# Eleven units of the first graph product in three split products instead of one float32 product

## The chip, the cores and the metric

The kernel runs on one core of one Trainium2 chip. The metric is device time in microseconds: before the change the median of three runs is 605.19 us (605.14 to 605.33).

## The reference, cut to what matters

```python
# x: 4096 x 128, adj: 4096 x 4096, all float32
h = relu(layernorm(x))
d = adj.sum(axis=1) ** -0.5
x = x + ((adj * d[:, None] * d[None, :]) @ h) @ W.T         # first graph layer
h = relu(layernorm(x))
node = h @ W1                                               # 4096 x 16
mix = einsum('nk,nkf->nf', node, einsum('nc,kcf->nkf', h, W2))
x = x + relu(adj @ mix + node @ b)                          # second graph layer
```

The change is in the first `adj @ h`, the first product below.

## The kernel before, in words

The 4096 rows are 32 tiles of 128, the columns of the transposed adjacency 8 chunks of 512. For each tile `k` the features `feat[k]` are the normalized rows, scaled by `d` (ACT, L478). The first product adds `feat[k]` times the 128x512 piece of adjacency `(k, c)` into PSUM bank `total[c]`, for the seven chunks `c` = 0 to 6 at a time; the eighth chunk follows later, between the products with W2 (`last_chunk`, L998). One float32 product stands in the trace as two MATMULs, each with a weight load of its own.

Tiles come in groups of four, and the order of the eight groups is called places: places 0 to 6 are tiles `k` = 0 to 27 (L949), place 7 is `k` = 28 to 31 (L1049), there chunk by chunk, each chunk being complete at its end (`s_done`). The features of a place need its row degrees: DVE sums four pieces per column group (`column_sum`, L730 to L737) and the strips of adjacency (`add_strip`, L720); PE adds over the partitions with eight one-column products (`row_sums`, L924); DVE and ACT make the inverse root and the coefficients (`degrees`, L747 to L754; L503); ACT writes the four tiles of features. The row sums of place `p`+1 are issued inside the last tile of place `p`, after its chunk 1, so that five chunks of matmuls stand behind them.

Adjacency lies in SBUF in two forms: units (4 tiles x 512 columns, 1 MB, in 13 slots) and strips (pieces of one tile's row, in a ring). SP issues their loads in one written order: `load_panel(q)` (L341) brings the units of column group `q`, `load_strip` (L327) waits until PE and DVE are through with what lay there, `load_last_rows` (L347) brings three units of place 7, and `load_last_units` (L360) the units of the eighth chunk. Panel 7 and the last rows wait for the end of place 5.

W2 is loaded by a DMA that ACT issues at the start of place 5 (L514), split by ACT into a high part (`w2_hi`, L520) and by DVE into a low part (`split_w2`, L769). `three` (L941 to L943) is the product of two operands split in this way, in three fp32r products: high by high, high by low, low by high. It is used for the W2 products and, in another order, for the second graph product.

In place 7 PE alternates the chunks with what starts the next stage: `y_product(0)` after chunk 1, `y_product(1)` after chunk 3 (L936), the transposes after chunk 5 (L962), then `last_chunk` and `nodes` (L972, L973). ACT and DVE carry the finished banks out of PSUM between (`leave_psum`) and prepare the first two groups (`prep_x1`, `prep_var`, `prep_ln`, `normed`).

Of the kernel before, what the change touches and what calls it, by code (L numbers as in the profile page):

```python
# [5 lines left out]
P = 128  # L6
ALU = mybir.AluOpType
# [40 lines left out]

LAST_UNITS = [(1, 5), (5, 5), (3, 7), (4, 7), (7, 7), (0, 8), (2, 8), (6, 8)]
E = 3  # L50


FIRST = 4
# [7 lines left out]
def two_graph_layers(nc, x_in, adj, adj_t, w_t, w1, w2, b, out):  # L61
    N, F = x_in.shape
    K = w1.shape[1]
    T = N // P
# [14 lines left out]
    with ExitStack() as ctx:  # L79
        def sb(name, shape, dtype=F32):  # L80
            return ctx.enter_context(nc.sbuf_tensor(name, shape, dtype))

        def sem(name):
            return ctx.enter_context(nc.semaphore(name))

        def alloc(stack, name, shape, dtype=F32):
            return stack.enter_context(nc.sbuf_tensor(name, shape, dtype))
# [29 lines left out]

        with ExitStack() as early:
            slots = alloc(early, "slots", [P, 13, UJ * CH])
        units = sb("units", [P, NU * UJ * CH])  # L120
        mixed_hi = sb("mixed_hi", [P, N], F32R)
        mixed_lo = sb("mixed_lo", [P, N], F32R)
# [7 lines left out]

        with ExitStack() as early:
            strips = alloc(early, "strips", [P, TR, CH])
        prods = sb("prods", [P, G, 2 * KQ * F])
        accs = sb("accs", [P, G, KQ * F])
        with ExitStack() as early:
# [17 lines left out]
        with ExitStack() as early:  # L153
            part = alloc(early, "part", [P, NM * CH])
            near = alloc(early, "near", [P, 2 * CH])
            col_sum = alloc(early, "col_sum", [P, CH])
        prop_t = sb("prop_t", [P, N])
        node_t = prop_t[0:K, :]
        prop_g = sb("prop_g", [P, CH])
# [32 lines left out]
        s_root = sem("root_ready")  # L192
        s_coef = sem("coefficients_ready")
        s_feat = sem("features_ready")
        s_step = sem("step_multiplied")
        s_done = sem("chunk_complete")
        s_v = sem("vector_steps")
# [110 lines left out]
        def far_of(q, t):  # L308
            n = far_width(q)
            return slot_run(FAR_SLOT[q], NC - 1 - (q + E))[:, t * n:(t + 1) * n]  # L310

        @block.sync
        def _(sp):
            def load_natural(k):
# [73 lines left out]

            sp.wait_ge(s_natsum, 4 * G)
            for q in range(4, NC):  # L390
                sp.wait_ge(s_step, (q - 1) * G)
                load_panel(q)
                if q == 4:
                    load_x(2)
                if q < NM:
                    load_strips(q * G, (q + 1) * G)
                else:
                    load_last_rows()
                load_last_units(q - 1)
            sp.wait_ge(s_step, NM * G)  # L400
            load_last_units(NM)
            sp.wait_ge(s_done, NM - E - 1)
            load_last_units(NC)
# [60 lines left out]
        def _(act):  # L464
# [28 lines left out]
            act.wait_ge(s_w, 48)  # L493
            for dst in (w1_hi, w1_both):
                nc.scalar.activation(dst[:, 0:K], w1_raw[:, :], ACT.Copy).then_inc(s_w1, 1)
            for q in range(1, NC):
                if q in FAR_SLOT:
                    act.wait_ge(s_far[q - 1], 16)
                    for t in range(G):
                        nc.scalar.activation(far_of(q, t), far_of(q, t), ACT.Copy,  # L500
                                             accum_out=natsum[:, q, t:t + 1]).then_inc(s_natsum, 1)
                act.wait_ge(s_rows, q)
                nc.scalar.activation(root[:, q * G:(q + 1) * G], rows[:, q * G:(q + 1) * G], ACT.Sqrt,  # L503
                                     bias=zero[:, 0:1]).then_inc(s_root, 1)
                act.wait_ge(s_coef, G + q)
                for t in range(G):
                    features(q * G + t, q % 2)
                if q == 4:
                    std_x(2)
                if q == E + 2:  # L510

                    act.wait_ge(s_step, LATE)
                    act.wait_ge(s_strip_added, LATE)
                    act.dma_start(w2_raw[:, :].rearrange("c (k f) -> c k f", f=F),  # L514
                                  w2.rearrange("k c f -> c k f")).then_inc(s_w, 16)
                if q == E + 3:
                    act.wait_ge(s_w, 64)
                    for b_ in range(Q):
                        cols = slice(b_ * CH, (b_ + 1) * CH)
                        nc.scalar.activation(w2_hi[:, cols], w2_raw[:, cols], ACT.Copy).then_inc(s_w2, 1)  # L520

            def leave_psum(c):
                act.wait_ge(s_done, c + 1)
                nc.scalar.activation(prop_t[:, c * CH:(c + 1) * CH], total[c][:, :], ACT.Copy).then_inc(s_evac, 1)
# [9 lines left out]
            def std(g):  # L534
                act.wait_ge(s_var2, g + 1)
                nc.scalar.activation(tmp[:, 0, 0:G], tmp[:, 4, 0:G], ACT.Sqrt, bias=zero[:, 0:1]).then_inc(s_std2, 1)
# [66 lines left out]

            act.wait_ge(s_done, 1)
            nc.scalar.activation(prop_g[:, :], total[0][:, :], ACT.Copy).then_inc(s_pg, 1)
            act.wait_ge(s_done, 2)
            act.wait_ge(s_y, 1)
            nc.scalar.activation(prop_g[:, :], total[1][:, :], ACT.Copy).then_inc(s_pg, 1)
            leave_psum(2)
            std(0)  # L610
            normed(0, first=True)
            leave_psum(4)
            high_part(0, 0, slot_used=False)
# [47 lines left out]
        def _(dve):  # L661
# [103 lines left out]
            def split_w2():  # L765
                dve.wait_ge(s_w2, Q)
                for q in range(Q):
                    cols = slice(q * CH, (q + 1) * CH)
                    nc.vector.tensor_tensor(w2_lo[:, cols], w2_raw[:, cols], w2_hi[:, cols].bitcast(F32),  # L769
                                            ALU.subtract).then_inc(s_w2_lo, 1)  # L770

            dve.wait_ge(s_w1, 2)
            for dst in (w1_lo[:, 0:K], w1_both[:, K:2 * K]):
                nc.vector.tensor_tensor(dst, w1_raw[:, :], w1_hi[:, 0:K].bitcast(F32),
                                        ALU.subtract).then_inc(s_w1_lo, 1)
            for q in range(1, NC):
                column_sum(q)
                degrees(q)
                if q < NM:
                    for k in range(q * G, (q + 1) * G):  # L780
                        add_strip(k)
                if q == 4:
                    stats_x(2)
                    scales_x(2)
            split_w2()

            def leave_psum(c):
                dve.wait_ge(s_done, c + 1)
                nc.vector.tensor_copy(prop_t[:, c * CH:(c + 1) * CH], total[c][:, :]).then_inc(s_evacv, 1)
# [82 lines left out]

            prep_x1(0, v)
            prep_var(0, v)
            leave_psum(3)
            prep_ln(0, v)
            leave_psum(5)
            prep_x1(1, v)
            prep_lo(0, 0)
# [38 lines left out]
        def _(pe):  # L918
# [20 lines left out]
            def three(dst, left, right, first=True, last=True):  # L939
# [2 lines left out]
                nc.tensor.matmul(dst, lh, rl, start=False, stop=False)  # L942
                return nc.tensor.matmul(dst, ll, rh, start=False, stop=last)  # L943

            for k in range(NM * G):
                pe.wait_ge(s_feat, k + 1)
                pe.wait_ge(s_ring[k % RS], ring_landed(k))
                for c in range(NM):
                    ins = nc.tensor.matmul(total[c][:, :], feat[:, k, :], chunk_of(k, c), start=k == 0, stop=False)  # L949
                    if k % G == G - 1 and k // G + 1 > E and c == 1:  # L950
                        row_sums(k // G + 1)
                ins.then_inc(s_step, 1)

                if k % G == G - 1 and k // G + 1 <= E:
                    row_sums(k // G + 1)

            def transposes(g, first=False):
                if not first:
# [85 lines left out]

            pe.wait_ge(s_feat, T)
            pe.wait_ge(s_last_rows, 16 * (NM - E - 1))
            for c in range(NM):
                for k in range(NM * G, T):
                    ins = nc.tensor.matmul(total[c][:, :], feat[:, k, :], chunk_of(k, c), start=False, stop=k == T - 1)  # L1049
                ins.then_inc(s_done, 1)  # L1050
                if c == 1:
                    y_product(0, first=True)
                if c == 3:
                    y_product(1, node_used=False)
                if c == 5:
                    pe.wait_ge(s_pg, 2)
                    transposes(0, first=True)
# [66 lines left out]
```

## Time and profile before

| | |
|---|---|
| span of the profiled execution | 605.1 us |
| device time of that execution | 606.84 us |
| median of the runs | 605.19 us |
| PE busy | 544.7 us, 90% of the span |
| DVE busy | 414.0 us, 68% |
| ACT busy | 277.4 us, 46% |
| POOL busy | 100.0 us, 17% |
| mean DMA rate over the span | 241 GB/s |
| share of PE in the chain that ended last | 75% |

Busy times are shares of one profiled execution. PE is busy without a gap from 150 us to about 300 us; the gaps lie before that. The first product ends near 265 us, the W2 products near 410 us, the rest is the second graph product.

### The profile page before, as it was taken

How to read it: one execution, taken by the hardware profiler on the slowest of the kernel's cores; microseconds unless marked ns; L12 is line 12 of the kernel's file. 1: busy time of each engine (PE TensorE's matmuls, PEld its weight loads, DVE VectorE, ACT ScalarE, POOL GpSimd, SP SyncE). 2: the span in 40 equal slices, each digit the busy share in tenths (PEclk: the TensorE clock that was granted, in tenths of full speed). 3: DMA queues.
4: the chain of work that ended last, by engine and by line, in shares of the span. 5: the costliest groups of instructions: out<-in, count | busy, mean ns of one | idle time of the engine just before them, and what ended most of it. 6: DMA issues, size and time to landing. Idle time of an engine off the chain costs nothing.

```text
span 605.1 us, 6464 instructions
## 1 busy us (share of the span) xinstructions
PE 544.7 (90%) x1952; PEld 348.4 (58%) x1952; DVE 414.0 (68%) x750; ACT 277.4 (46%) x489; POOL 100.0 (17%) x115
## 2 busy tenths in 40 slices
PE   0954396989999999999999999898999999999997
PEld 0321242444444444557777777676787787777875
DVE  2545767959694314237678888869777877877875
ACT  4254120200101011225667668777666666666663
POOL 0000000000000000004455656789000000000000
PEclk9978599898999999999999999999999999999999
DMA  8999989999396686810000000007999999999931
GB/s 352 399 425 398 420 299 413 391 371 381 132 345 201 216 292 219 312 62 1 1 2 1 1 1 1 2 1 227 357 356 358 385 345 376 359 356 381 359 134 35
DMA packets 62044, 146.19 MB, mean 242 GB/s; under 512 B 2480, under 2 KB 8768, under 8 KB 59456
## 3 DMA queue, kind: packets, MB, share of 16 engines
q1 hardware_dynamic: 56944, 142.61, 63.8%
q10 hardware_dynamic: 5072, 3.23, 1.8%
q8 instruction: 14, 0.23, 0.1%
q14 instruction: 14, 0.11, 0.1%
HBM read 143.74 MB, written 2.10 MB: 241 GB/s over the span
## 4 chain that ended last, share of the span: by engine, by line
PE 75%; DVE 8%; DMA 8%; SPq 5%; ACT 2%; issue 2%; DVEq 0%; ACTq 0%
PE ps L949 22%; PE ps L1013 18%; PE ps L1019 10%; DMA slots<-adj_t 5%; SPq L341 4%; PE ps L1049 4%; PE ps L998 4%; PE ps L941 4%; PE ps L943 4%; PE ps L942 4%; DMA slots<-adj 3%; DVE accs L842 2%; DVE adj_lo L852 1%; PE ps L1005 1%; PE ps L936 1%
## 5 line engine op out<-in xcount | busy, mean ns | idle before, releaser
L852 DVE TENSOR_TENSOR adj_lo<-units,adj_hi 128x2048 fp32r<-128x2048 f32 x64 | 149.1, 2333 | 37.0 <-ACT adj_hi L576 37.0
L576 ACT ACTIVATE adj_hi<-units 128x2048 fp32r<-128x2048 f32 x64 | 122.8, 1922 | 61.8 <-PE ps L1019 61.8
L949 PE MATMUL ps<-strips,feat 128*128 128x512 f32 x248 | 117.5, 620 | 24.1 <-ACT feat L478 24.1
L1013 PE MATMUL ps<-adj_hi,mixed_hi 128*128 128x512 f32 x256 | 101.4, 396 | 1.2 <-ACT adj_hi L576 1.2
L949 PEld LDWEIGHTS ps<-strips,feat 128*128 128x128 f32 x248 | 49.7, 202 | 89.3 <-issue 77.3
L1013 PE MATMUL ps<-adj_hi,mixed_lo 128*128 128x512 f32 x256 | 99.9, 390 | 0.0
L430 POOL TENSOR_TENSOR accs<-accs,prods 128x512 f32<-128x512 f32 x32 | 45.4, 1418 | 318.0 <-DVE accs L842 317.7
L565 ACT ACTIVATE prods<-ps,node 128x128 f32<-128x128 f32 x256 | 69.7, 385 | 33.1 <-PE ps L943 25.6
L949 PE MATMUL ps<-slots,feat 128*128 128x512 f32 x144 | 72.2, 637 | 7.5 <-ACT feat L478 7.5
L1019 PE MATMUL ps<-adj_lo,mixed_hi 128*128 128x512 f32 x256 | 70.8, 398 | 1.3 <-DVE adj_lo L852 1.3
L720 DVE TENSOR_TENSOR part<-part,strips 128x3072 f32<-128x3072 f32 (+6 forms) x27 | 60.3, 2232 | 12.6 <-DMA strips<-adj_t 11.0
L503 ACT ACTIVATE root<-rows,zero 128x4 f32<-128x4 f32 x7 | 2.1, 297 | 123.2 <-DVE rows L747 75.2
L1013 PEld LDWEIGHTS ps<-adj_hi,mixed_hi 128*128 128x128 f32 x256 | 48.1, 188 | 17.4 <-issue 6.1
L941 PE MATMUL ps<-w_hi,h_hi 128*128 128x512 f32 x128 | 53.9, 421 | 3.9 <-DVE accs L842 3.9
L1019 PEld LDWEIGHTS ps<-adj_lo,mixed_hi 128*128 128x128 f32 x256 | 45.6, 188 | 16.4 <-DVE adj_lo L852 7.5
L1013 PEld LDWEIGHTS ps<-adj_hi,mixed_lo 128*128 128x128 f32 x256 | 48.1, 188 | 9.7
L949 PEld LDWEIGHTS ps<-slots,feat 128*128 128x128 f32 x144 | 28.3, 201 | 40.5 <-issue 32.5
L842 DVE SCALAR_TENSOR_TENSOR accs<-ps,node,prods 128x128 f32<-128x128 f32 x128 | 36.0, 344 | 22.0 <-PE ps L943 12.5
L943 PE MATMUL ps<-w_hi,h_lo 128*128 128x512 f32 x128 | 50.2, 392 | 0.0
L942 PE MATMUL ps<-w_lo,h_hi 128*128 128x512 f32 x128 | 50.0, 391 | 0.0
L842 DVE SCALAR_TENSOR_TENSOR accs<-ps,node,accs 128x128 f32<-128x128 f32 x128 | 35.8, 343 | 0.4
L941 PEld LDWEIGHTS ps<-w_hi,h_hi 128*128 128x128 f32 x128 | 24.1, 188 | 11.9 <-DVE accs L842 6.0
(103 smaller groups left out, 520.9 us busy)
## 6 DMA issues: line engine op xcount, KB each, us to landing
units<-adj_t SPq DMA_DIRECT2D x64, 1024.0 KB, 7.0
slots<-adj_t SPq DMA_DIRECT2D x25, 1024.0 KB, 13.1
slots<-adj SPq DMA_DIRECT2D x5, 2048.0 KB, 18.0
strips<-adj_t SPq DMA_DIRECT2D x4, 1792.0 KB, 16.8
strips<-adj_t SPq DMA_DIRECT2D x4, 1536.0 KB, 16.0
strips<-adj_t SPq DMA_DIRECT2D x4, 1280.0 KB, 14.5
strips<-adj_t SPq DMA_DIRECT2D x4, 1024.0 KB, 9.5
strips<-adj_t SPq DMA_DIRECT2D x8, 512.0 KB, 4.3
```

The costliest lines, as they stand in the source:

```text
L430: step.inc(nc.gpsimd.tensor_tensor(a, a, p[:, CH:2 * CH], ALU.add))
L565: ins = nc.scalar.activation(prods[:, t, k * F:(k + 1) * F], mix_bank(q, t)[:, kk * F:(kk + 1) * F], ACT.Copy, scale=node[:, par, t * K + ...
L576: nc.scalar.activation(adj_hi[u % 2][:, :], unit[u], ACT.Copy).then_inc(s_hi, 1)
L720: nc.vector.tensor_tensor(dst, dst, strip_ahead(k), ALU.add).then_inc(s_strip_added, 1)
L842: ins = nc.vector.scalar_tensor_tensor(out=acc, in0=mix_bank(q, t)[:, kk * F:(kk + 1) * F], scalar=node[:, par, t * K + k:t * K + k + 1], ...
L852: nc.vector.tensor_tensor(adj_lo[u % 2][:, :], unit[u], adj_hi[u % 2][:, :].bitcast(F32), ALU.subtract).then_inc(s_lo, 1)
L941: nc.tensor.matmul(dst, lh, rh, start=first, stop=False)
L942: nc.tensor.matmul(dst, lh, rl, start=False, stop=False)
L943: return nc.tensor.matmul(dst, ll, rh, start=False, stop=last)
L949: ins = nc.tensor.matmul(total[c][:, :], feat[:, k, :], chunk_of(k, c), start=k == 0, stop=False)
L1013: nc.tensor.matmul(out_bank[h][:, :], m, adj_hi[u % 2][:, j * CH:(j + 1) * CH], start=False, stop=False)
L1019: ins = nc.tensor.matmul(out_bank[h][:, :], tile(mixed_hi, u * UJ + j), adj_lo[u % 2][:, j * CH:(j + 1) * CH], start=False, stop=(u == NU ...
```

## The change

A unit is cut into two halves of two tiles (128x1024). Of place 5 the units of chunks 2, 3, 4 are treated so, of place 6 chunks 2 to 5, of place 7 chunks 3 to 6: eleven units, 22 halves, 44 pieces `(k, c)`. ACT copies a half to fp32r (the high part, in the freed part of the strip buffer), DVE writes half minus high part over the half (the low part), and the four tiles of features of the place are split likewise. PE leaves these pieces out of its float32 loop and multiplies the halves by `three` behind the place's last strip, each half raising `s_half`. The row sums of the next place move from the last tile into the row of halves, ahead of the last three. Panel 7 and the last rows now wait for `s_half` of place 5, the last units of place 8 for that of place 6. A high part whose buffer is used again waits until the half in it has been multiplied. The load of W2 moves from the start of place 5 behind the high part of half 11 (in place 6), its split into place 7; `degrees(7)` on DVE stands behind the low parts of place 6.

```diff
+W2_AT = 11
...
+CUT = {5: (2, 3, 4), 6: (2, 3, 4, 5), 7: (3, 4, 5, 6)}
+HALVES = [(_p, _c, _j) for _p in CUT for _c in CUT[_p] for _j in range(2)]
+HIGH_AT = [12, 14, 16, 18, 20, 12] + [18, 20, 14, 16, 12, 14, 16, 12] + [0, 2, 4, 6, 8, 10, 0, 2]
...
+        def halves_of(p):
...
+        def half_unit(n):
+            p, c, j = HALVES[n]
+            return slots[:, UNIT_SLOT[p, c + 1], j * 2 * CH:(j + 1) * 2 * CH]
+        def half_low(n):
+            p, c, j = HALVES[n]
+            return slots_r[UNIT_SLOT[p, c + 1]][:, j * 2 * CH:(j + 1) * 2 * CH]
+        def half_high(n):
+            return pairs_r[HIGH_AT[n] // 2]
+        def half_used(n):
+            return max([m + 1 for m in range(n) if HIGH_AT[m] == HIGH_AT[n]], default=0)
...
         @block.sync
...
             for q in range(4, NC):
-                sp.wait_ge(s_step, (q - 1) * G)
+                if q < NM:
+                    sp.wait_ge(s_step, (q - 1) * G)
+                else:
+                    sp.wait_ge(s_half, halves_of(q - 2)[1])
                 load_panel(q)
...
-            sp.wait_ge(s_step, NM * G)
+            sp.wait_ge(s_half, halves_of(NM - 1)[1])
             load_last_units(NM)
...
+            def features_high(q):
+                act.wait_ge(s_feat, (q + 1) * G)
+                nc.scalar.activation(feat_split(q)[0],
+                                     feat[:, q * G:(q + 1) * G, :].rearrange("p t f -> p (t f)"),
+                                     ACT.Copy).then_inc(s_feat_hi, 1)
+            def half_high_part(n):
+                used = half_used(n)
+                if used > halves_of(NM)[0]:
+                    act.wait_ge(s_done, HALVES[used - 1][1] + 1)
+                elif used > 0:
+                    act.wait_ge(s_half, used)
+                nc.scalar.activation(half_high(n)[:, :], half_unit(n), ACT.Copy).then_inc(s_half_hi, 1)
...
-                if q == E + 2:
+                if q not in CUT:
+                    continue
+                features_high(q)
+                first, end = halves_of(q)
+                if q == NM - 2:
                     act.wait_ge(s_step, LATE)
                     act.wait_ge(s_strip_added, LATE)
-                    act.dma_start(w2_raw[:, :].rearrange("c (k f) -> c k f", f=F),
-                                  w2.rearrange("k c f -> c k f")).then_inc(s_w, 16)
-                if q == E + 3:
-                    act.wait_ge(s_w, 64)
-                    for b_ in range(Q):
-                        cols = slice(b_ * CH, (b_ + 1) * CH)
-                        nc.scalar.activation(w2_hi[:, cols], w2_raw[:, cols], ACT.Copy).then_inc(s_w2, 1)
+                if q == NM:
+                    act.wait_ge(s_step, NM * G)
+                    act.wait_ge(s_strip_added, NM * G)
+                    end = first + 2
+                for n in range(first, end):
+                    half_high_part(n)
+                    if n == W2_AT:
+                        act.wait_ge(s_half, first + 2)
+                        act.dma_start(w2_raw[:, :].rearrange("c (k f) -> c k f", f=F),
+                                      w2.rearrange("k c f -> c k f")).then_inc(s_w, 16)
...
             act.wait_ge(s_done, 1)
             nc.scalar.activation(prop_g[:, :], total[0][:, :], ACT.Copy).then_inc(s_pg, 1)
+            first = halves_of(NM)[0]
+            for n in range(first + 2, first + 4):
+                half_high_part(n)
+            act.wait_ge(s_w, 64)
+            act.wait_ge(s_half, halves_of(NM - 1)[1])
+            for b_ in range(Q):
+                cols = slice(b_ * CH, (b_ + 1) * CH)
+                nc.scalar.activation(w2_hi[:, cols], w2_raw[:, cols], ACT.Copy).then_inc(s_w2, 1)
             act.wait_ge(s_done, 2)
             act.wait_ge(s_y, 1)
             nc.scalar.activation(prop_g[:, :], total[1][:, :], ACT.Copy).then_inc(s_pg, 1)
+            for n in range(first + 4, first + 6):
+                half_high_part(n)
+            std(0)
             leave_psum(2)
-            std(0)
+            for n in range(first + 6, first + 8):
+                half_high_part(n)
             normed(0, first=True)
             leave_psum(4)
...
+            def features_low(q):
+                dve.wait_ge(s_feat_hi, q - NM + 3)
+                high, low = feat_split(q)
+                nc.vector.tensor_tensor(low, feat[:, q * G:(q + 1) * G, :].rearrange("p t f -> p (t f)"),
+                                        high.bitcast(F32), ALU.subtract).then_inc(s_feat_lo, 1)
+            def half_low_parts(a, b_):
+                for n in range(a, b_):
+                    dve.wait_ge(s_half_hi, n + 1)
+                    nc.vector.tensor_tensor(half_low(n), half_unit(n), half_high(n)[:, :].bitcast(F32),
+                                            ALU.subtract).then_inc(s_half_lo, 1)
...
-            split_w2()
+            column_sum(NM - 2)
+            for q in range(NM - 2, NM):
+                first, end = halves_of(q)
+                degrees(q)
+                for k in range(q * G, (q + 1) * G):
+                    add_strip(k)
+                    if k == q * G + 1:
+                        features_low(q)
+                half_low_parts(first, first + 5)
+                column_sum(q + 1)
+                half_low_parts(first + 5, end)
+            degrees(NM)
+            features_low(NM)
+            first = halves_of(NM)[0]
+            half_low_parts(first, first + 4)
...
             prep_x1(0, v)
             prep_var(0, v)
+            half_low_parts(first + 4, first + 6)
             leave_psum(3)
             prep_ln(0, v)
+            half_low_parts(first + 6, first + 8)
+            split_w2()
             leave_psum(5)
...
+            def multiply_half(n, done=False):
+                p, c, j = HALVES[n]
+                high, low = feat_split(p)
+                pe.wait_ge(s_feat_lo, p - NM + 3)
+                pe.wait_ge(s_half_lo, n + 1)
+                for i in range(2):
+                    t, cols = 2 * j + i, slice(i * CH, (i + 1) * CH)
+                    ins = three(total[c][:, :], (tile(high, t), tile(low, t)),
+                                (half_high(n)[:, cols], half_low(n)[:, cols]),
+                                first=False, last=done and i == 1)
+                return ins
...
             for k in range(NM * G):
                 pe.wait_ge(s_feat, k + 1)
                 pe.wait_ge(s_ring[k % RS], ring_landed(k))
+                p = k // G
+                last = k % G == G - 1
                 for c in range(NM):
+                    if c in CUT.get(p, ()):
+                        continue
                     ins = nc.tensor.matmul(total[c][:, :], feat[:, k, :], chunk_of(k, c), start=k == 0, stop=False)
-                    if k % G == G - 1 and k // G + 1 > E and c == 1:
-                        row_sums(k // G + 1)
+                    if last and p not in CUT and p + 1 > E and c == 1:
+                        row_sums(p + 1)
                 ins.then_inc(s_step, 1)
...
-                if k % G == G - 1 and k // G + 1 <= E:
-                    row_sums(k // G + 1)
+                if last and p + 1 <= E:
+                    row_sums(p + 1)
+                if last and p in CUT:
+                    first, end = halves_of(p)
+                    for n in range(first, end):
+                        multiply_half(n).then_inc(s_half, 1)
+                        if n == end - 4:
+                            row_sums(p + 1)
...
+            half = halves_of(NM)[0]
             for c in range(NM):
-                for k in range(NM * G, T):
-                    ins = nc.tensor.matmul(total[c][:, :], feat[:, k, :], chunk_of(k, c), start=False, stop=k == T - 1)
-                ins.then_inc(s_done, 1)
+                if c in CUT[NM]:
+                    multiply_half(half)
+                    multiply_half(half + 1, done=True).then_inc(s_done, 1)
+                    half += 2
+                else:
+                    for k in range(NM * G, T):
+                        ins = nc.tensor.matmul(total[c][:, :], feat[:, k, :], chunk_of(k, c), start=False,
+                                               stop=k == T - 1)
+                    ins.then_inc(s_done, 1)
```

## Rows read from the trace of the kernel before

**Rows 1.** Chain of waits, 0 to 300 us: start us, us, what.
```profile
135.64 22.80 PE ps L949 x46
...
183.37 0.79 PE ps L924 x8
184.16 24.14 PE ps L949 x56
...
238.41 6.87 PE ps L1049 x16
...
275.02 0.23 PE ps L941
...
277.79 1.72 PE ps L998 x4
...
285.54 0.23 PE ps L942
...
288.73 1.72 PE ps L998 x4
```

**Rows 2.** What PE waited for in the whole run: us, times, longest.
```profile
PE ps L949 <- ACT feat L478: 31.7, 7, 15.1
...
PE ps L941 <- DVE accs L842: 3.9, 5, 2.4
```

**Rows 3.** Groups of instructions by form, 0 to 300 us: busy us, mean ns | idle before.
```profile
L949 PEld LDWEIGHTS ps<-strips,feat 128*128 128x128 f32 x248 | 49.7, 202 | 89.3 <-issue 77.3 <-ACT feat L478 12.0
...
L941 PEld LDWEIGHTS ps<-w_hi,h_hi 128*128 128x128 f32 x24 | 4.5, 189 | 1.1 <-issue 0.2
...
L732 DVE TENSOR_TENSOR near<-near,slots 128x1024 f32<-128x1024 f32 x15 | 18.4, 1225 | 10.0 <-DMA slots<-adj_t 9.8
...
L737 DVE TENSOR_TENSOR col_sum<-near,part 128x512 f32<-128x512 f32 x7 | 4.8, 693 | 0.2
...
L500 ACT ACTIVATE slots<-slots 128x1024 f32<-128x1024 f32 x4 | 4.2, 1045 | 6.6 <-DMA slots<-adj 6.6
...
L520 ACT ACTIVATE w_hi<-w_raw 128x512 fp32r<-128x512 f32 x4 | 2.2, 612 | 0.0
```

**Rows 4.** Instructions of DVE in order of time, 150 to 275 us.
```profile
186.00 5.21 DVE L720 TENSOR_TENSOR part<-part,strips 128x1024 f32<-128x1024 f32 x4
...
200.45 1.23 DVE L732 TENSOR_TENSOR near<-near,slots 128x1024 f32<-128x1024 f32 x1 [5.11 <-DMA slots<-adj_t]
...
226.87 1.23 DVE L730 TENSOR_TENSOR near<-slots 128x1024 f32<-128x1024 f32 x1 [7.41 <-DMA slots<-adj_t]
...
234.04 0.16 DVE L747 COPY rows<-ps 128x4 f32<-128x4 f32 x1 [4.50 <-PE ps L924]
```

**Rows 5.** DMAs that SP issued, in order of time, 140 to 275 us.
```profile
188.59 0.93 SPq L341 DMA_DIRECT2D slots<-adj_t  x2
...
215.38 1.09 SPq L341 DMA_DIRECT2D slots<-adj_t  x1
```

**Rows 6.** Instructions of ACT and its queue in order of time, 150 to 275 us.
```profile
188.65 0.85 ACTq L514 DMA_DIRECT2D w_raw<-w  x1
...
235.98 1.65 ACT L478 ACTIVATE feat<-xs,coef 128x128 f32<-128x128 f32 x4 [1.44 <-DVE coef L754]
```

**Rows 7.** DMA issues: KB each, us to landing (first row 180 to 262 us, second whole run).
```profile
w_raw<-w ACTq DMA_DIRECT2D x1, 0.5 KB, 11.4
...
slots<-adj SPq DMA_DIRECT2D x1, 3072.0 KB, 28.8
```

**Rows 8.** Instructions of PE in order of time, with the idle time before.
```profile
24.18 6.28 PE L949 MATMUL ps<-strips,feat 128*128 128x512 f32 x14 [1.18 <-ACT feat L478]
...
135.64 1.22 PE L949 MATMUL ps<-slots,feat 128*128 128x512 f32 x1 [2.52 <-ACT feat L478]
```

**Rows 9.** Stretches: length, busy us of PE, PEld, DVE, ACT, POOL, clock, DMA share, GB/s.
```profile
24.00:26.00 2.00, 1.82 (x4) 0.87 (x5) 2.00 (x1) 0.13 (x1) 0.00 (x0) 1.00 1.09 330
...
134.50:136.00 1.50, 0.36 (x1) 0.36 (x2) 1.43 (x4) 0.90 (x3) 0.00 (x0) 0.50 0.96 333
```

More of the change, by code:

```diff
@@ L119, in two_graph_layers @@
             slots = alloc(early, "slots", [P, 13, UJ * CH])
+        with ExitStack() as early:
+            slots_r = [alloc(early, f"slot_r{i}", [P, UJ * CH], F32R) for i in range(13)]
         units = sb("units", [P, NU * UJ * CH])
@@ L132, in two_graph_layers @@
             strips = alloc(early, "strips", [P, TR, CH])
+        with ExitStack() as early:
+            pairs_r = [alloc(early, f"pair_r{i}", [P, 2 * CH], F32R) for i in range(TR // 2)]
         prods = sb("prods", [P, G, 2 * KQ * F])
@@ L156, in two_graph_layers @@
             col_sum = alloc(early, "col_sum", [P, CH])
+        with ExitStack() as early:
+            part_r = alloc(early, "part_r", [P, NM * CH], F32R)
+            near_r = alloc(early, "near_r", [P, 2 * CH], F32R)
         prop_t = sb("prop_t", [P, N])
@@ L194, in two_graph_layers @@
         s_feat = sem("features_ready")
+        s_feat_hi = sem("split_features_high_ready")
+        s_feat_lo = sem("split_features_low_ready")
+        s_half_hi = sem("half_unit_high_ready")
+        s_half_lo = sem("half_unit_low_ready")
+        s_half = sem("half_unit_multiplied")
         s_step = sem("step_multiplied")
@@ L310, in far_of, with feat_split @@
             return slot_run(FAR_SLOT[q], NC - 1 - (q + E))[:, t * n:(t + 1) * n]
+        def halves_of(p):
+            mine = [n for n, h in enumerate(HALVES) if h[0] == p]
+            return mine[0], mine[-1] + 1
+        def half_unit(n):
[8 more added lines that the diff above has]
+            return max([m + 1 for m in range(n) if HIGH_AT[m] == HIGH_AT[n]], default=0)
+        def feat_split(p):
+            a, b_ = {5: (0, 2), 6: (3, 4), 7: (1, None)}[p]
+            low = near_r[:, 0:CH] if b_ is None else part_r[:, b_ * CH:(b_ + 1) * CH]
+            return part_r[:, a * CH:(a + 1) * CH], low
         @block.sync
@@ L775, in _ @@
                                         ALU.subtract).then_inc(s_w1_lo, 1)
-            for q in range(1, NC):
+            def features_low(q):
[8 more added lines that the diff above has]
+                                            ALU.subtract).then_inc(s_half_lo, 1)
+            for q in range(1, NM - 2):
                 column_sum(q)
                 degrees(q)
-                if q < NM:
-                    for k in range(q * G, (q + 1) * G):
-                        add_strip(k)
+                for k in range(q * G, (q + 1) * G):
+                    add_strip(k)
                 if q == 4:
@@ L784, in _ @@
                     scales_x(2)
-            split_w2()
+            column_sum(NM - 2)
+            for q in range(NM - 2, NM):
+                first, end = halves_of(q)
+                degrees(q)
+                for k in range(q * G, (q + 1) * G):
+                    add_strip(k)
+                    if k == q * G + 1:
[7 more added lines that the diff above has]
+            half_low_parts(first, first + 4)
             def leave_psum(c):
```

## The prediction

> **What bounds the kernel now.** I read the chain of waits first. Up to about 136 us it hops between DMA, DVE, ACT and PE; from 135.64 us on it is PE alone through the rest of the first product, float32 products with eight row sums between them [rows 1]. Then I read what PE waited for: its waits for features (31.7 us) lie before 136 us, and only 3.9 us of waiting stand behind the W2 products [rows 2]. So in places 5 to 7 each microsecond of PE is one of the whole, as long as the other engines keep ahead of it. Third, the instructions of DVE, SP and ACT in order of time, for where DVE waits for data and how long the chain from row sums to features is; their rows stand at the steps below.
>
> **The price of a piece (k, c).** In 24.14 us PE starts 56 float32 passes [rows 1]: 0.431 us each, two for a piece, 0.862 us. The split products of the W2 stage are three for a piece. From 275.02 to 277.79 there are 12 of them, 0.231 us each; from 285.54 to 288.73 14, 0.228 us [rows 1]. I take 0.229, so 0.687 a piece and 0.175 us less than now. With 44 pieces that is 44 x 0.175 = 7.7 us less work for PE (7.5 to 8.1 by the two stretches). Both kinds load weights for each pass, in 189 to 202 ns [rows 3], and both prices contain that load. Turning from float32 to fp32r costs nothing that the rows show: the stretch from 275.02 begins right behind float32 products.
>
> **The clockwork of place 5.** Place 5 begins behind the row sums of 183.37 (0.79 us) and ten passes (4.31): 188.5 us. Its 16 float32 pieces take 13.8 us, so PE asks for the first half at 202.3 and needs 6 x 0.687 = 4.12 us for three halves, 1.374 each. ACT's copy of a half is a 128x1024 operation, 1.045 us, DVE's difference 1.225 us; the feature splits are 128x512, 0.61 us on ACT and about 0.7 on DVE [rows 3]. ACT starts on the halves at 188.6 and has five by 194. DVE ends the strips at 191.2 now [rows 4], 191.9 with the feature split; five low parts at 1.25 us: 198.1; the column sum for place 6 (three operations of 1.225, two of 0.7, about 5.1 us with their waits): 203.3. PE wants it at 202.3 + 4.1 = 206.4. Three microseconds of cover. The unit that it waits for in the trace of before is first read at 200.45 [rows 4], 11.9 us after its issue [rows 5]; even then the sum ends at 204.4. Behind these row sums come three halves, 4.1 us. The chain from row sums to four tiles of features is 3.6 us (234.04 to 235.98 + 1.65) [rows 4, 6], and PE needs only the first tile when place 6 begins: hidden. If the cover goes, its lateness is paid one to one.
>
> The DMA that loaded W2 ran beside that panel, 11.4 us to landing [rows 7], and is now elsewhere. The Trainium skill (DMA: Bandwidth & Descriptors, Issuing engines are not separate DMA queues) says that what ACT and SP issue runs on the same DMA engines and interleaves; the late panel agrees, and by that rule W2 now takes its share from place 7's loads instead: the fourth rival below.
>
> **The seam between places 6 and 7.** Place 6 starts at 202.3 + 8.2 + 0.8 + 0.1 = 211.4; 12 float32 pieces (10.3) and five halves (6.9) end at T = 228.6. Panel 7 is issued at 211.5; in the trace of before it was read 11.5 us after issue, behind two other units [rows 4, 5], which gives 223, and the column sum ends at 225.6 at the latest: in time for T. Then the row sums (0.8) and three halves (4.1): PE ends place 6 at T + 5.0 with 0.1 for the turn.
> But the chain now starts late. Halves 11, 12, 13 reuse buffers, so their high parts wait for halves 8, 9, 10 on PE, with 0.17 us for a result to leave the array (a pass of 0.39 us every 0.23 in the trace). High 11 runs from T - 2.6 to T - 1.5. Behind it ACT issues the W2 DMA, 0.85 us [rows 6] and some 0.05; high 12 ends at T + 0.5, high 13 at T + 1.5. Low 13 ends at T + 2.8, and only then does DVE turn to `degrees(7)`. Plus the chain of 3.6: all four tiles of features, which chunk 0 of place 7 waits for, at T + 6.4. PE stands still for 1.4 us, and I take 1.5 with the start of a matmul. Before, this cover was enough (features at 237.6, place 7 at 238.4). Bounds: without the DMA issue in ACT's row it is 1.0; with another 0.9 us of ACT's queue, 2.4. Behind the DMA issue and the waits on ACT queue the root and the features of place 7, behind low 13 on DVE the degrees, and PE waits for both.
>
> **Place 7.** Let S be its start, 235.1 (before 238.4). ACT makes highs 14 and 15 before S + 2.7, copies chunk 0 at S + 4.2, highs 16 and 17 to 6.3, W2's high part (4 x 0.612) to 8.6 if W2 has landed (issued about 227, plus 11.4 [rows 7]: S + 3.5), copies chunk 1 to 9.2, highs 18 and 19 to 11.3. DVE has low 17 at 7.6, low 19 at 13.7. PE wants halves 16 at S + 14.9 and 18 at S + 17.7: at least 4 us ahead. Highs 20 and 21 wait for chunk 3 (S + 14.3), low 21 ends at S + 18.7, wanted from S + 20.9. W2's low part, moved behind it, ends at S + 21.3; then come `leave_psum(5)` and `prep_x1(1)` to 23.2, the difference for `nodes` to 23.9, wanted at S + 27.1. All hidden, by 2 to 7 us. The moves of `std(0)`, SP's two waits and the feature split lie in the same cover. The 2.8 us that place 7 saves (16 x 0.175) are in the 7.7. What follows moves forward as a whole: PE waits only 3.9 us behind the products there [rows 2], and its loads hang on DVE steps that move too.
>
> **The sum.** -7.7 + 0.1 + 1.5 = -6.1 us. The profiled execution took 606.84 us (span 605.1 and 1.7 around it), 1.65 above the median of 605.19; taken from the median that is 599.1 us. Its own range is 598.2 to 600.4 (7.5 to 8.1 saved, 1.0 to 2.4 lost).
>
> **Rivals.**
> 1. No stall at the seam: ACT and DVE are a little earlier than I count, or features come in time. Then 605.19 - 7.6 = 597.6. For it: the shortfall is 1.4 us out of a chain of nine steps. Against: each step is a measured duration, and the order is fixed. Chance 0.08.
> 2. The stall drops the clock. After 2.52 us of waiting, with one-column products before, the granted clock was 0.50 (1.2 GHz) [rows 8, 9], and 46 passes took 22.80 us, 3.0 us more than at 0.431 [rows 1]. After 1.18 us it stayed at 1.00 [rows 8, 9]. The forecast's 1.5 us lies nearer the second. Time 599.1 + 3.0 = 602.1. Chance 0.12. The Trainium skill (TensorE: Matmul & The Clock Gate, Why this matters for your kernels) advises against gaps longer than the one that fell here; by it this rival could not happen, and the row contradicts it.
> 3. The row sums of place 6 or 7 come late, since five low parts now stand before each column sum on DVE. Against: 3 us of cover in both places. It costs 1 to 3 us: about 601. Chance 0.09.
> 4. Slower: W2 lands late. It now travels with place 7's last rows and the last units, and ACT's row has its copy behind the wait: chunk 1's copy, highs 18 to 21 and the normalization stand behind it. ACT's place for it is S + 6.4, the cover about 4.5 us, so each microsecond past S + 10.9 is one of the whole. It ends slower than 606.4 from S + 18.2 on (10.9 + 6.1 + 1.2), 253 us, some 26 us after its issue. The nearest row is 11.4, but a 3 MB load landed after 28.8 us [rows 7]. At 28.8 it lands at 256, S + 21: 609. Chance 0.04.
> 5. The split does not pay: the products run at 0.287 us or more here (0.862 / 3), because ACT and DVE write the same memory. Then 605.2 + 1.5 = 606.7. Against: the W2 stage runs at 0.23 with both engines busy. Chance 0.03.
>
> **How the numbers follow.** Forecast 0.64, rivals 0.08, 0.12, 0.09, 0.04, 0.03. The range 597.4 to 602.3 takes in the forecast and rivals 1 and 2 and most of 3. A measurement here tells 0.2% (1.2 us) from no change: faster below 604.0 holds the forecast, rivals 1 to 3 save a tail of the third (0.91), the same 0.04, slower 0.05.
>
> **What would show it.** Right: float32 and split products in places 5 to 7 at 0.431 and 0.229 us from start to start; the row sums of place 6 and 7 without a wait on PE; one wait of PE for `feat` of 1 to 2.4 us at about 233.6, clock 1.00 behind it; `nodes` some 6 us earlier. Wrong: a wait of PE for the low parts or for the column sum, a clock of 0.5 after 234, W2's copy on ACT waiting for a DMA, or an end that gives back what the first product gained.

## The result, and the profile after

The changed kernel took 597.42 us (median of 4 executions, 596.62 to 601.24), the kernel before 605.16 us beside it (604.16 to 605.33): a ratio of 0.9868, 95% interval 0.983 to 0.9906. On 605.19 that is 597.2 us, 8.0 us less where 6.1 were forecast, and just below the range's end of 597.4. The profiled execution gained less, 606.84 to 601.24. That spread is the first thing to explain.

Two profiles of different executions are best compared between two marks that both have: the row sums of place 5, which begin before anything that the change moves, and the first product of the eighth chunk, behind everything that it moves. The chain of waits of the kernel before has the first at 183.37 [rows 1], the second here:

```profile
264.67 3.43 PE ps L998 x8
```

The same chain (start us, us, what) of the changed kernel follows. L1038 are the row sums, L1079 and L1191 the float32 products, L1055 is the first of the three split products, L1134 the eighth chunk:

```profile
133.38 0.80 PE ps L1038 x8
...
136.67 22.76 PE ps L1079 x46
159.43 0.79 PE ps L1038 x8
...
184.35 0.79 PE ps L1038 x8
...
203.27 0.23 PE ps L1055
...
207.40 0.79 PE ps L1038 x8
208.19 0.35 PE ps L1055
...
229.59 1.07 ACT pair_r L559
230.68 1.23 DVE slot_r L871
...
232.01 0.30 ACT root L568
...
233.75 1.66 ACT feat L529 x4
235.44 7.13 PE ps L1191 x16
...
259.23 3.43 PE ps L1134 x8
```

Between the marks lie 81.30 us before and 74.88 after: 6.42 us gained. In front of them the changed kernel is 1.0 us slower, behind them 0.2 faster. At 229.59 the chain leaves PE for the seam between places 6 and 7: high part 13, its low part, degrees, features, and PE again at 235.44. There PE waits, the only time in these places (us, times, longest):

```profile
PE ps L1191 <- ACT feat L529: 0.9, 1, 0.9
```

The clock held behind it (stretch, then the columns of [rows 9]):

```profile
234.00:236.00 2.00, 1.14 (x5) 0.47 (x4) 0.00 (x0) 1.97 (x6) 0.00 (x0) 1.00 0.18 37
```

ACT at the seam, in order of time:

```profile
226.87 1.06 ACT L559 ACTIVATE pair_r<-slots 128x1024 fp32r<-128x1024 f32 x1 [9.66 <-PE ps L1057]
226.87 0.02 ACT L592 MOVE_SHAPE w_raw<-w  x1
226.93 0.85 ACTq L592 DMA_DIRECT2D w_raw<-w  x1
228.22 1.06 ACT L559 ACTIVATE pair_r<-slots 128x1024 fp32r<-128x1024 f32 x1 [0.30 <-PE ps L1057]
229.59 1.06 ACT L559 ACTIVATE pair_r<-slots 128x1024 fp32r<-128x1024 f32 x1 [0.30 <-PE ps L1057]
```

The W2 load is issued while high part 11 runs, and highs 12 and 13 start when PE frees their buffers, not when ACT's queue does. The rest of DVE's clockwork, in order of time, answers to [rows 4]:

```profile
192.53 5.76 DVE L871 TENSOR_TENSOR slot_r<-slots,pair_r 128x1024 fp32r<-128x1024 f32 x5
198.21 1.22 DVE L815 TENSOR_TENSOR near<-slots 128x1024 f32<-128x1024 f32 x1
...
202.71 0.69 DVE L822 TENSOR_TENSOR col_sum<-near,part 128x512 f32<-128x512 f32 x1
...
220.19 1.22 DVE L815 TENSOR_TENSOR near<-slots 128x1024 f32<-128x1024 f32 x1
...
227.96 3.94 DVE L871 TENSOR_TENSOR slot_r<-slots,pair_r 128x1024 fp32r<-128x1024 f32 x3 [5.10 <-ACT pair_r L559]
231.82 0.15 DVE L832 COPY rows<-ps 128x4 f32<-128x4 f32 x1
```

Neither column sum waits for data any more. The first is ready at 203.4 (202.71 + 0.69), four microseconds before PE takes it.

### The profile page after: what moved, and what is told of

The parts are those of the page before. It is cut to its first block, busy times and chain, and to the rows that moved or that the text cites. A ratio compares the mean times of both kernels' runs of the same rounds, so it can differ in the third digit from the quotient of the medians.

```text
span 599.5 us, 6626 instructions
## 1 busy us (share of the span) xinstructions
PE 539.0 (90%) x1996; PEld 357.6 (60%) x1996; DVE 441.1 (74%) x775; ACT 300.9 (50%) x514; POOL 100.0 (17%) x115
## 4 chain that ended last, share of the span: by engine, by line
PE 73%; DVE 9%; DMA 8%; SPq 5%; ACT 3%; issue 2%; DVEq 0%; ACTq 0%
PE ps L1149 19%; PE ps L1079 18%; PE ps L1155 10%; PE ps L1055 5%; PE ps L1057 5%; PE ps L1056 5%; DMA slots<-adj_t 5%; SPq L389 4%; PE ps L1134 4%; DMA slots<-adj 3%; DVE accs L953 2%; PE ps L1191 2%; DVE adj_lo L963 2%; PE ps L1141 1%; PE ps L1050 1%
## 5 line engine op out<-in xcount | busy, mean ns | idle before, releaser
L1079 PE MATMUL ps<-strips,feat 128*128 128x512 f32 x248 | 118.0, 625 | 23.5 <-ACT feat L529 23.4
L1079 PEld LDWEIGHTS ps<-strips,feat 128*128 128x128 f32 x248 | 50.0, 203 | 88.9 <-issue 77.9
L1055 PE MATMUL ps<-w_hi,h_hi 128*128 128x512 f32 x128 | 53.8, 420 | 3.8 <-DVE accs L953 3.8
L1079 PE MATMUL ps<-slots,feat 128*128 128x512 f32 x88 | 47.2, 663 | 7.5 <-ACT feat L529 7.5
L1079 PEld LDWEIGHTS ps<-slots,feat 128*128 128x128 f32 x88 | 17.8, 208 | 28.1 <-issue 20.1
L559 ACT ACTIVATE pair_r<-slots 128x1024 fp32r<-128x1024 f32 x22 | 21.9, 1047 | 22.9 <-PE ps L1057 22.7
```

The lines of the kernel that those rows point to most:

```text
L1055: nc.tensor.matmul(dst, lh, rh, start=first, stop=False)
```

## The experiments

Theory A: between the marks the change is worth 6.4 us in every execution; what the timed medians show beyond or below that is the first 184 us (the head), where the granted clock falls or holds differently in each execution of either kernel. Theory B: the timed executions gain more in places 5 to 7 than the profiled one.

All profiles in one table (us; the two marks and the span give the three parts):

| kernel | up to the first mark | between the marks | behind | span |
|---|---|---|---|---|
| before | 183.4 | 81.30 | 340.4 | 605.1 |
| changed | 184.4 | 74.88 | 340.3 | 599.5 |
| e1, changed again | 184.7 | 74.87 | 340.2 | 599.7 |
| e2, early row sums | 184.8 | 74.37 | 340.2 | 599.4 |
| e3, before, filled | 178.3 | 81.30 | 342.0 | 601.6 |
| e4, changed, filled | 177.2 | 74.84 | 340.2 | 592.2 |
| e5, before, fuller | 175.8 | 81.30 | 340.4 | 597.5 |
| e6, changed, fuller | 177.5 | 74.84 | 340.2 | 592.6 |
| e7, fuller and early | 175.7 | 73.79 | 340.1 | 589.6 |
| e8, two products | 185.4 | 68.37 | 340.2 | 594.0 |
| e9, W2 last | 180.4 | 74.87 | 340.2 | 595.4 |
| e10, four products | 179.9 | 83.68 | 341.5 | 605.1 |

Between the marks each kernel repeats to 0.04 us. The part up to the first mark, the same work in the changed kernel, e1 and e9, takes 184.4, 184.7 and 180.4 us. Two profiles are over a microsecond longer behind the second mark, e3 and e10, and both show the clock falling behind one wait in the W2 stage (see e3). So the head is the largest place of the scatter, but not the only one, as theory A has it.

**e1: the same kernel again.** No edit.

> The changed kernel once more, nothing altered. Theory A (the head): from the start of place 3 on the change is worth 6.6 us (profiles: 469.5 us before, 462.8 after), and what the timed median gained beyond that (7.7) comes from the first 137 us, where the granted clock falls at other moments in each execution. Then the spans scatter by some 4 us and go with the mean granted clock (594.8 at 0.974, 599.5 at 0.960 so far), and the part behind the start of place 3 is again 462.8 +- 0.3 in the profile. Theory B (the seam): the timed executions don't have the 0.86 us stall between places 6 and 7 nor the clock that goes with it; then the times sit at about 596.7 whatever the clock, and a profile without that stall turns up.

600.95 us (599.88 to 602.26, 6 executions) against 606.15 (603.71 to 608.58, 14): ratio 0.9911, 0.9879 to 0.9943. The part between the marks is the same to 0.01 us. Now the gain is 5.2 us, where the first timing gave 7.7. The spans go with the mean clock, if loosely: 598.1 at 0.964 and 599.7 at 0.960, but also 598.6 at 0.966; the kernel before 601.9 at 0.974, 606.5 at 0.961. A least-squares fit of span on mean clock and kernel, over the 10 executions of the changed kernel in the first timing and e1 and the 14 of the kernel before in e1, gives 0.38 us for 0.001 of clock and 6.5 us (standard error 0.3) for the change, and leaves 0.8 us of scatter. That is theory A; B expected times of about 596.7 us whatever the clock.

**e2: the seam mended, first way.**

```diff
-                        if n == end - 4:
+                        if n == (end - 4 if p == NM - 2 else first):
                             row_sums(p + 1)
...
                 column_sum(q + 1)
+                if q == NM - 1:
+                    degrees(NM)
                 half_low_parts(first + 5, end)
-            degrees(NM)
```

ACT's root and features of place 7 move ahead of highs 11 to 13 likewise.

> The row sums of place 7 move from behind half 10 to behind half 6 of place 6; DVE's degrees(7) moves ahead of the last three low parts of place 6, ACT's root and features of place 7 ahead of the last three high parts. If the stall at the seam is the chain buffer reuse - high part - low part - degrees - features, it is gone: no wait of PE for features behind place 6, and 0.86 us less behind the start of place 3 (462.0 instead of 462.8); the time 0.9 us below that of the changed kernel. If the stall came from something else that reaches place 7 (the last rows, the panel), PE still waits about 0.9 us. If the moved chain gets in the way of the halves, PE waits for a low part in place 6.

The wait for features is gone, so it was this chain. But 0.51 us came of it, not 0.86: PE now waits once for a low part, because the features keep ACT until 228.97 and high 11 is late.

```profile
PE ps L1063 <- DVE slot_r L878: 0.4, 1, 0.4
```

The time, 601.19 us (597.98 to 603.26), can't show half a microsecond.

**e3 and e4: the head's gaps filled, in both kernels.**

```diff
+            def keep_warm(n):
+                for _ in range(n):
+                    nc.tensor.matmul(total[0][0:P - K, :], w1_hi[:, K:P].bitcast(F32), xs[:, 28 * P:32 * P],
+                                     start=False, stop=False)
             for k in range(NM * G):
+                if k == 2:
+                    keep_warm(6)
...
+                    keep_warm((12, 3, 0)[p])
                     row_sums(p + 1)
+                    keep_warm(2)
```

> The kernel before, with products by zero weights (they add zeros to bank 0) on PE in the gaps of the head: 6 before tile 2, 12 before the row sums of place 1, 3 before those of place 2, and 2 behind each of the three. If the granted clock falls in the head because PE stands still, it now stays at 1.00 there in nearly all executions, the scatter of the times shrinks to some tenths, and the kernel gets 2 to 6 us faster (a fall before place 3 costs 3.0 us, one before place 2 some 3, where data were not what was waited for). If zeros don't hold the clock, or the gaps are longer than the filling, the time is within 1 us of before.

> The changed kernel with the same filling as the run on the kernel before. Theory A: against that run it is faster by 6.6 us (6.2 to 7.0), the worth of the change without the head's clock. Theory B: by 7.5 us or more.

602.84 us (601.1 to 603.42) and 595.8 us (594.03 to 596.95): 7.0 us apart, the upper end of what theory A expected, and 3.3 and 5.2 us below the same kernels unfilled beside them. Place 3's 46 passes took 20.01 us instead of 22.8 in both, with the clock at 1.00 (first e3, then e4):

```profile
133.38 20.01 PE ps L956 x46
132.28 20.01 PE ps L1086 x46
```

The expected shrinking of the scatter failed: both stood in clusters, e3 near 599.5 at a mean clock of 0.991 and near 601.3 at 0.988. The profile of e3 is of the second cluster and shows where: behind PE's wait of 2.38 us in the W2 stage, at 376.9 to 379.3, the clock falls (same columns as above):

```profile
376.00:378.00 2.00, 0.90 (x4) 0.40 (x3) 1.54 (x8) 2.00 (x9) 1.73 (x3) 1.00 0.00 0
378.00:380.00 2.00, 0.73 (x2) 0.63 (x3) 2.00 (x9) 1.36 (x4) 0.70 (x1) 0.89 0.00 0
380.00:382.00 2.00, 2.00 (x6) 1.52 (x5) 1.38 (x5) 0.00 (x0) 1.77 (x3) 0.50 0.02 4
```

The kernel before has the same wait, of 2.37 us up to 384.33, and its clock held:

```profile
384.00:386.00 2.00, 1.67 (x7) 1.41 (x8) 1.98 (x9) 0.42 (x2) 1.57 (x2) 1.00 0.02 4
```

e10 shows the fall once more, behind a wait of 2.50 us up to 383.27, and it is e10 that takes 341.5 us behind the second mark:

```profile
380.00:385.00 5.00, 2.50 (x8) 1.74 (x7) 3.74 (x16) 3.22 (x11) 3.29 (x4) 0.77 0.00 2
```

Nine profiles have this wait, at 2.4 to 2.5 us; in the other seven the clock held.

**e5 and e6: fuller filling, that wait too.** The edit against e3 and e4; the two products in the wait have weights other than zero, and their result is not used.

```diff
-                    keep_warm(6)
+                    keep_warm(7)
-                    keep_warm((12, 3, 0)[p])
+                    keep_warm((16, 3, 0)[p])
...
+                    if g == NC - 2 and t == 0 and q == Q - 1:
+                        pe.wait_ge(s_node_t, g + 1)
+                        for _ in range(2):
+                            nc.tensor.matmul(ps_t[:, :], w_ts[:, :], prop_g[:, :], start=True, stop=True)
```

> The kernel before with more filling: 7 zero products before tile 2, 16 before the row sums of place 1, and two products into a bank that is free then in the 2.4 us wait of the W2 stage (group 6, tile 0). In the run with less filling the executions stood in two clusters, 599.5 us at a mean clock of 0.991 and 601.4 at 0.988, and the profile of a slow one shows the clock at 0.50 to 0.76 behind that 2.4 us wait. Theory A (what scatters is the clock behind PE's waits): no fall is left but those of the first 45 us, the mean clock is 0.993 or more in every execution, and the times lie within 1 us of each other, about 599. Theory B: the scatter of some 2 us stays although the clock doesn't.

> The changed kernel with the same fuller filling. Theory A: 6.4 us below the kernel before with the same filling (the worth of places 5 to 7 in all profiles so far: 81.30 to 74.87 us from the row sums of place 5 to the eighth chunk), within 0.4 us, so some 592.7 us, and a scatter of under 1 us. If the change also earns something elsewhere, 7.4 us or more.

The kernel before: 599.34 us, five of six executions within 0.7 us, all at 0.995 or 0.997, the sixth 600.85 at 0.993. All within 1 us were expected; unfilled, beside it, eleven executions spread over 5.4 us. So most of its scatter was the clock behind those gaps. The changed kernel: 593.91 us (592.44 to 595.25, clocks 0.992 to 0.997), a spread of 2.8 us where under 1 was expected. The difference of the two, 5.4 us, is also less than the expected 6.4: between the marks it is 6.46 us in the two profiles, but the head of e6's profiled execution was 1.7 us longer, its clock 0.66 from 45 to 55 us where e5 had 0.83. A fall that the filling didn't reach is left.

**e7: the seam mended, second way, with the fuller filling.** The edit against e6; on ACT the features of place 7 move ahead of highs 11 to 13, as in e2.

```diff
+                        if p == NM - 1 and n == first:
+                            row_sums(p + 1)
                         multiply_half(n).then_inc(s_half, 1)
-                        if n == end - 4:
+                        if p == NM - 2 and n == end - 4:
                             row_sums(p + 1)
...
-                half_low_parts(first, first + 5)
+                ahead = first + (5 if q == NM - 2 else 4)
+                half_low_parts(first, ahead)
                 column_sum(q + 1)
+                if q == NM - 1:
+                    half_low_parts(ahead, first + 5)
+                    degrees(NM)
                 half_low_parts(first + 5, end)
-            degrees(NM)
```

> The changed kernel with the fuller filling and the seam mended in a second way: row sums of place 7 ahead of all halves of place 6, DVE's column sum for them ahead of the fifth low part, degrees of place 7 behind it, ACT's features of place 7 ahead of the last three high parts. The first way took the 0.86 us wait away but put 0.37 us before a low part in its place, because the features came 1.4 us later on ACT than they do here. Expected: no wait of PE in places 5 to 7 over 0.2 us, 74.0 us from the row sums of place 5 to the eighth chunk (74.87 now, 74.37 the first way), and 0.9 us below the changed kernel with the same filling.

No wait of PE in places 5 to 7, 73.79 us between the marks, 1.05 less than e6: the wait of 0.86 and the slow restart behind it. 591.7 us (591.43 to 592.43), ratio 0.977 to the unfilled kernel before (0.9736 to 0.9804): the fastest of all that were run. Of its 2.2 us on e6 only the 1.05 is the seam; the profiled head is 1.8 us shorter than e6's.

**e8 and e10: two and four products for a piece.** e8 leaves out low features by high half; e10 adds low by low. The edit is e10's. Each ran once, 595.77 and 606.93 us, so only the stretch between the marks is read.

```diff
+                    nc.tensor.matmul(total[c][:, :], tile(low, t), half_low(n)[:, cols], start=False, stop=False)
                     ins = three(total[c][:, :], (tile(high, t), tile(low, t)),
```

> The changed kernel without the third product of each of the 44 pieces (low features by high half is left out). If PE alone set the pace, places 5 to 7 would be 44 x 0.2295 = 10.1 us shorter. By the seam as I now read it, the halves then come every 0.92 us, faster than ACT and DVE pass on the three reused buffers (1.06 and 1.23 us): the last low part ends at T + 3.1 (T the end of half 10), the features are there at T + 6.7, PE ends place 6 at T + 4.1 and waits 2.6 us. So 8 us shorter (66.9 instead of 74.87 us from the row sums of place 5 to the eighth chunk), with a wait for features of 2.2 to 2.8 us; about 3 us less of that gain if the clock falls behind such a wait. If the seam was set by something that is bound to PE's own pace, the wait stays at 0.9.

> The changed kernel with a fourth product for each of the 44 pieces (low by low). 44 more products at 0.2295 us are 10.1 us if PE alone sets the pace. By the seam as I read it, the three halves behind half 10 now take 5.5 us instead of 4.1 and cover the chain to the features, so the wait of 0.86 us and the restart behind it (0.26) go: 9.0 us more, 83.9 from the row sums of place 5 to the eighth chunk, and no wait for features there. If the halves are paced by ACT or DVE, the fourth product is partly free: under 82.

e10: 8.8 us more (83.68), 9.0 expected, and the first chunks of place 7 run in 6.87 us with no wait for features:

```profile
236.49 6.87 PE ps L1192 x16
...
263.61 3.43 PE ps L1135 x8
```

PE sets the pace of the halves, and a longer tail behind half 10 covers the seam. e8: 6.5 us less, 8.0 expected without a fall of the clock and 5 with one. The wait came at 2.23 us, and the clock did fall behind it, so that the next 16 passes took 8.83 us instead of 6.87:

```profile
PE ps L1191 <- ACT feat L529: 2.2, 1, 2.2
```

```profile
231.97 8.83 PE ps L1191 x16
```

```profile
228.00:230.00 2.00, 1.74 (x7) 0.84 (x5) 1.46 (x8) 0.30 (x1) 0.00 (x0) 1.00 0.80 230
230.00:232.00 2.00, 0.03 (x1) 0.04 (x1) 0.20 (x2) 1.70 (x5) 0.00 (x0) 1.00 0.59 112
232.00:234.00 2.00, 2.00 (x3) 0.97 (x4) 1.14 (x2) 2.00 (x3) 0.00 (x0) 0.52 0.96 359
234.00:236.00 2.00, 2.00 (x4) 0.73 (x4) 1.92 (x2) 0.47 (x1) 0.00 (x0) 0.62 1.05 400
```

**e9: the W2 load behind high 13.** `W2_AT = 13` for 11.

> The changed kernel with the W2 load issued behind high part 13 instead of 11, so that nothing of it stands between the three high parts. The prediction charged its issue with 0.9 us of ACT's row; by that the features of place 7 would now come some 0.5 us earlier and PE's wait at the seam fall from 0.86 to about 0.4 us. As I read the trace of the changed kernel, ACT issues it while high part 11 is still running, so it costs nothing: the wait stays at 0.86, and places 5 to 7 at 74.87 us from the row sums of place 5 to the eighth chunk.

The wait of PE at the seam and the part between the marks are unchanged:

```profile
PE ps L1191 <- ACT feat L529: 0.9, 1, 0.9
```

So the issue cost nothing in ACT's row. This execution (597.17 us, one run) also shows the head by itself. Its 2.5 us wait behind the row sums of place 3 left the clock at 1.00, and its span is 595.4 us with nothing different between the marks or behind them:

```profile
132.11 0.80 PE ps L1038 x8
135.41 20.01 PE ps L1079 x46
155.42 0.79 PE ps L1038 x8
156.21 24.14 PE ps L1079 x56
180.35 0.79 PE ps L1038 x8
```

In the first profile of the changed kernel the same stretch, row sums to row sums, took 26.05 us (133.38 to 159.43); here 23.31. That is 2.7 of the 4.0 us by which this head is shorter.

## Why the prediction was right or wrong

- **What bounds the kernel; the price of a piece.** Right. From 203.27 to 207.40 18 split products took 4.13 us, 0.229 each; e10 moves with the number of products, e8 up to its stall. The bounds of the sum were added up wrongly: the two stretches of the W2 stage give 7.5 to 7.9 us, not 8.1, and the upper end of the forecast's own range is 600.2, not 600.4. Neither bears on the miss.
- **Place 5.** Right. The column sum ended at 203.4, the row sums took it at 207.4, and PE waited for nothing. Worked out were 203.3 and 206.4 in the times of the kernel before, whose place 5 began 1.0 us earlier.
- **The seam.** Right in its mechanism, wrong in one term. The order of the chain is as foretold, high 13 to features. But the W2 issue was charged to ACT's row with 0.9 us and ran beside high 11 (the rows of ACT above; e9 agrees). The wait was 0.86 us, not 1.4, and near the 1.0 that was worked out without the issue. With the restart behind it (16 passes in 7.13 us, before 6.87 [rows 1]) the seam cost 1.1 us instead of 1.5. The turns from row sums back to split products cost a bit more than the 0.1 allowed: two first products that took some 0.1 us longer each (0.35 instead of 0.23 us).
- **Place 7, W2.** Right: nothing there waits. W2 landed 6.3 us after its issue instead of 11.4 [rows 7], and not beside place 7's loads, as the prediction had it: of the 562 packets that moved from 226 to 236 us 528 were its own. The Trainium skill (DMA: Bandwidth & Descriptors, Issuing engines are not separate DMA queues) has the transfers of all issuers interleave on the same DMA engines; the panel of place 6 (two units, median 6.7 us to landing instead of 8.4) and W2, each faster once they no longer ran side by side, agree.
- **The sum.** 6.42 us between the marks against 6.1: the seam and the turns account for 0.2 of the difference. Over the first timing and the series of e1 and e5, the kernel before has a mean of 605.93 us (29 executions) and the changed one 599.83 (10, none of them from e5's series): 6.1 us, standard error 0.7.
- **What failed: "taken from the median" and "a measurement here tells 0.2% (1.2 us) from no change".** The forecast was set on a median of three executions that lay within 0.2 us of each other, and the range held the change's own unknowns alone: the clock in the head, which falls or holds anew in each execution, was put at nothing. The profiled execution, 1.65 us above them, was the sign that was read as a constant to be subtracted. The kernel before scatters from 603.35 to 608.79 us, the changed one from 596.62 to 602.26; four executions gave a gain of 7.7, the next six 5.2. Two of the first four had a mean clock of 0.974, higher than any of the next six (0.960 to 0.966). The medians of those four and those six lie 3.5 us apart, so the range needed some 2 us more on each side (an estimate from these two medians). Of the 1.9 us that the first timing showed beyond the forecast, 0.3 belong to the change. The rest was the luck of which executions were timed, and in e1 it fell the other way; for the two fast ones, of which there is no trace, this rests on their mean clock and the fit.
- **The rivals.** 1: no, the stall is there in each profile of the changed kernel as it stands, though 597.4 is near its 597.6: a time that matched for another reason. 2: not at 0.86 us; it came true in e8, at 2.23 us. The Trainium skill (TensorE: Matmul & The Clock Gate, Why this matters for your kernels) warns of longer gaps than that; here waits of 2.2 to 2.5 us were enough, in some executions. 3 to 5: nothing in the traces; the row sums waited for no column sum, W2 was there in time, the split products ran at 0.229 us.

Left open: what decides, in one execution, whether the clock falls behind a wait of 2.4 us. The Trainium skill (TensorE: Matmul & The Clock Gate, What's actually happening) says that the count of slow matmuls of one kernel differs from run to run, with where in the clock's own rhythm it starts; the profiles agree with that (22.8 or 20.0 us for the same 46 passes), but no run here set that start. The series ran on different chips (1 for e1 to e4, 12 for e5 to e8, 8 for e9 and e10; none is on record for the first timing). On chip 1 alone the kernel before took 603.71 to 608.58 us, so the scatter is not one between chips; whether the chip had a part in the gap between the first timing and e1 stays open.

## What to carry to other kernels

Compare two profiles between marks that both kernels have, in front of and behind the change, before reading medians; this kernel, whose TensorE waits some 2.5 us in several places, had a scatter of 5 us of its own, and the range must hold it. Where buffers are used again in a short round (multiply, copy, difference, multiply), look at what stands on the same engines behind the round: here the degrees of the next place. Gaps of TensorE that can't be closed can be filled: products whose result is not used took 3.3 and 6.2 us off the kernel before (e3, e5) and 5.2 us off the changed one (e4).

## What the runs showed of the hardware that was not expected

ACT's DMA issue (0.85 us) ran while an ACT copy of 1.06 us was under way and delayed neither that copy nor the next one. A wait of PE of 2.4 to 2.5 us left the clock at 2.4 GHz in some executions and was followed by 1.2 GHz in others of the same stretch: in two of nine profiles in the W2 stage, and in five of seven unfilled ones behind the row sums of place 3. One of 0.86 us was never followed by a fall, in five profiles. With products by zero weights in the gaps of the head the clock was 1.00 through place 3 in all five filled profiles.
